# A graph layer with gathered rows: work moved to other slots of the chunk, and another split of the last chunk

## What was changed

Within the chunk, `edge_clips`, layer norm's `moments` and `edge_spans` move on VectorE from behind group 3 to behind group 4, `edge_sums` from behind group 4 to behind group 5, and `normalize` from behind group 5 to behind the embedding. On ScalarE the squares follow the last silu, the Gaussians come ahead of the norms, and layer norm's square root is last. The DMA queue asks for `ln_in` and `old_sum` ahead of the loads of a later chunk. The last chunk's 17 tiles are split 9 and 8 over the two halves (they were 14 and 3), which makes five groups of it where there were seven. The violation test's reductions run in the last chunk but one, and the flags are read ahead of the wait for the last window's store.

```diff
...
 CHUNKS = -(-EDGE_TILES // V)
-LAST_B = EDGE_TILES - (CHUNKS - 1) * V - T
+LAST_TILES = EDGE_TILES - (CHUNKS - 1) * V
+LAST_B = LAST_TILES // 2
+LAST_A = LAST_TILES - LAST_B
 WINDOW = 64
...
-            return 16 * LOADS_PER * (k + 1) + (16 if at == CHUNKS - 1 else 0)
-        def sub_rows(b_tiles):
-            return ((0, 0, T), (WINDOW, T, b_tiles))
+            return 16 * LOADS_PER * (k + 1) + (48 if at == CHUNKS - 1 else 0)
+        def sub_rows(at):
+            a, b = (LAST_A, LAST_B) if at == CHUNKS - 1 else (T, T)
+            return ((0, 0, a), (WINDOW, a, b))
...
-            return [v for v in range(g * GT, (g + 1) * GT)
-                    if at != CHUNKS - 1 or v % 2 == 0 or v // 2 < LAST_B]
+            return [v for v in range(g * GT, (g + 1) * GT) if at != CHUNKS - 1 or v < LAST_TILES]
+        def groups_of(at):
+            return GROUPS if at != CHUNKS - 1 else -(-LAST_TILES // GT)
...
                 c = 2 * k + b
-                b_tiles = LAST_B if at == CHUNKS - 1 else T
                 if from_chunk(at, 2):
...
                 done = rows_loaded[b]
-                for p0, t0, n in sub_rows(b_tiles):
+                for p0, t0, n in sub_rows(at):
                     first = c * V + t0
...
                 with nc.allow_non_contiguous_dma(reason="one receiver to every partition"):
-                    for s in range(2):
-                        sub0 = dst_flat[:, bass.ds(c * CHUNK + s * SUB, 1)]
+                    for s, (p0, t0, n) in enumerate(sub_rows(at)):
+                        sub0 = dst_flat[:, bass.ds(c * CHUNK + t0 * P, 1)]
                         sp.dma_start(base[b][s * WINDOW:(s + 1) * WINDOW, 0:1],
...
                 else:
-                    edges = EDGES - c * CHUNK
-                    whole, rest = edges // GROUP, edges % GROUP
-                    r = r_flat[c * CHUNK:c * CHUNK + whole * GROUP].rearrange("(g j) -> g j", g=whole)
-                    sp.dma_start(r_in[b][0:whole, :], r).then_inc(done, 16)
-                    r = r_flat[c * CHUNK + whole * GROUP:EDGES].rearrange("(a j) -> a j", a=1)
-                    sp.dma_start(r_in[b][whole:whole + 1, 0:rest], r).then_inc(done, 16)
+                    for g0, t0, n in ((0, 0, LAST_A), (8, LAST_A, LAST_B)):
+                        first, whole, rest = c * CHUNK + t0 * P, n * P // GROUP, n * P % GROUP
+                        r = r_flat[first:first + whole * GROUP].rearrange("(g j) -> g j", g=whole)
+                        sp.dma_start(r_in[b][g0:g0 + whole, :], r).then_inc(done, 16)
+                        r = r_flat[first + whole * GROUP:first + n * P].rearrange("(a j) -> a j", a=1)
+                        sp.dma_start(r_in[b][g0 + whole:g0 + whole + 1, 0:rest], r).then_inc(done, 16)
...
                 first_node = sp.value_load(dst_flat[0:1, bass.ds(c * CHUNK, 1)], min_val=0, max_val=NODES - 1)
-                if has_next(at, 3):
-                    load_rows(*after(k, b, 3), None if at is None else at + 3)
                 if from_chunk(at, 1):
...
                 sp.dma_start(old_sum[:, :], window).then_inc(window_read, 16)
+                if has_next(at, 3):
+                    load_rows(*after(k, b, 3), None if at is None else at + 3)
                 if norms:
...
-            sp.wait_ge(window_saved, 16 * CHUNKS)
             for b in range(2):
...
             sp.wait_ge(flag_ready, 1)
-            with sp.If(sp.value_load(flag[0:1, 0:1], min_val=0, max_val=P) > 0):
+            edges_again = sp.value_load(flag[0:1, 0:1], min_val=0, max_val=P)
+            norms_again = sp.value_load(flag[0:1, 1:2], min_val=0, max_val=P)
+            sp.wait_ge(window_saved, 16 * CHUNKS)
+            with sp.If(edges_again > 0):
                 sp.dma_start(node_sum[0:NODES, :].rearrange("n f -> (n f)").rearrange("(a b) -> a b", a=P),
...
                     sp.sem_inc(tile_done, 1)
-            with sp.If(sp.value_load(flag[0:1, 1:2], min_val=0, max_val=P) > 0):
+            with sp.If(norms_again > 0):
                 with sp.Fori(0, EARLY) as i:
...
                 pool.wait_ge(idx_ready, c + 1)
-                for g in range(GROUPS):
+                for g in range(groups_of(at)):
                     if from_chunk(at, 2) and g in (0, 4):
...
                         pe.wait_ge(win_copied, c)
-                every = [v for i in range(GROUPS) for v in tiles_of(at, i)]
+                every = [v for i in range(groups_of(at)) for v in tiles_of(at, i)]
                 ends = [max(v for v in every if v % 2 == s) for s in range(2)]
...
-                edge_weights(k, b, at, 5)
+                if at != CHUNKS - 1:
+                    edge_weights(k, b, at, 5)
                 if has_next(at):
...
-                edge_weights(k, b, at, 6)
+                if at != CHUNKS - 1:
+                    edge_weights(k, b, at, 6)
                 if has_next(at):
...
                 sum_messages(k, b, at, 4)
-                if has_next(at):
-                    edge_weights(*nxt, at_next, 0)
+                if at == CHUNKS - 1:
+                    return
+                edge_weights(*nxt, at_next, 0)
                 sum_messages(k, b, at, 5)
-                if at == CHUNKS - 1:
+                edge_weights(*nxt, at_next, 1)
+                sum_messages(k, b, at, 6)
+                if at == CHUNKS - 2:
                     sum_flags()
-                if has_next(at):
-                    edge_weights(*nxt, at_next, 1)
-                sum_messages(k, b, at, 6)
...
-            def copy_windows(c):
-                act.wait_ge(msg_summed, GROUPS * (c + 1))
+            def copy_windows(c, at=None):
+                act.wait_ge(msg_summed, GROUPS * c + groups_of(at))
                 nc.scalar.activation(win_sb[:, :], win_ps[:, 0:MSG], ACT.Copy).then_inc(win_copied, 1)
...
                 if has_next(at):
-                    for n in range(2, 7):
+                    for n in range(2, 8):
                         silu(c + 1, nxt[1], n)
...
                     edge_squares(c + 2)
-                if has_next(at):
-                    silu(c + 1, nxt[1], 7)
-                if has_next(at, 2):
+                    gaussians(c + 2)
                     edge_norms(c + 2)
...
                     deviation(turn_ln, c - LAG)
-                if has_next(at, 2):
-                    gaussians(c + 2)
...
             each_chunk(act, chunk)
-            copy_windows(CHUNKS - 1)
+            copy_windows(CHUNKS - 1, CHUNKS - 1)
             copy_placed(CHUNKS - 1)
...
                 full = at != CHUNKS - 1
-                for p0, n in ((0, P),) if full else ((0, T), (WINDOW, LAST_B)):
+                for p0, n in ((0, P),) if full else ((0, LAST_A), (WINDOW, LAST_B)):
                     p = slice(p0, p0 + n)
...
                 dve.wait_ge(span_step, c + 1)
-                for p0, n in ((0, P),) if full else ((0, T), (WINDOW, LAST_B)):
+                for p0, n in ((0, P),) if full else ((0, LAST_A), (WINDOW, LAST_B)):
                     p = slice(p0, p0 + n)
...
                 messages(k, b, at, 3)
+                messages(k, b, at, 4)
                 if has_next(at, 2):
...
                     edge_spans(*far, at_far)
-                messages(k, b, at, 4)
-                if has_next(at, 2):
-                    edge_sums(*far, at_far)
-                if at == CHUNKS - 1:
+                if at == CHUNKS - 2:
                     flags()
-                messages(k, b, at, 5)
+                if at != CHUNKS - 1:
+                    messages(k, b, at, 5)
+                    if has_next(at, 2):
+                        edge_sums(*far, at_far)
+                    messages(k, b, at, 6)
+                    if has_next(at, 2):
+                        edge_embedding(*far, at_far)
                 if norms:
                     normalize(ln_in[b], ln_out[b], turn_ln, c - LAG)
-                messages(k, b, at, 6)
-                if has_next(at, 2):
-                    edge_embedding(*far, at_far)
                 if at == CHUNKS - 1:
...
```

More of the change, by code:

```diff
@@ L40 @@
 TAIL = NODE_TILES - EARLY
-assert GT == 4 and 2 * LAST_B < V and CHUNKS % 2 == 0 and NODE_GROUPS % RING == 0 and LAG % 2 == 0
+assert GT == 4 and -(-LAST_TILES // GT) == 5 and 0 <= LAST_A - LAST_B <= 1 and LAST_A < T and CHUNKS % 2 == 0 and NODE_GROUPS % RING == 0 and LAG % 2 == 0
 def spread(ap, axis, n):
```

## What the kernel has to compute

```python
rhat = edge_vec / (jnp.linalg.norm(edge_vec, axis=-1, keepdims=True) + 1e-12)
Y1 = SQ3 * rhat
emb = _radial_embedding(edge_length)              # 8 Gaussians of the clipped length
h = jax.nn.silu(emb @ mlp_w0 + mlp_b0)
h = jax.nn.silu(h @ mlp_w1 + mlp_b1)
w = (h @ mlp_w2 + mlp_b2).reshape(-1, 4, MUL)
ss, vv = xs[senders], xv[senders]                 # projected node features
m0 = w[:, 0] * ss
m1 = w[:, 1][:, :, None] * ss[:, :, None] * Y1[:, None, :]
m2 = w[:, 2][:, :, None] * vv
m3 = w[:, 3] * (jnp.einsum('emc,ec->em', vv, Y1) / SQ3)
msg = jax.ops.segment_sum([m0, m3 | m1, m2], receivers)
x = _layernorm(x + (msg @ W_out) / 8 / 16)        # W_out0 for scalars, W_out1 for vectors
```

## Where the time went without the edit

| what | before |
|---|---|
| median of three runs | 4000.12 us (3994.87 to 4001.27) |
| profiled execution, its own time | 3998.63 us |
| span of its profile | 3996.9 us |
| busy: TensorE, VectorE, ScalarE, GpSimd | 3023.7, 2633.0, 1225.3, 2954.0 us |
| mean granted TensorE clock | 0.892 |
| VectorE, the six operations of one group of messages, mean | 542, 415, 545, 581, 541, 278 ns |
| landing of layer norm's rows `ln_in`, median from issue | 1.9 us |

### Profiler output for the unedited kernel

The page is one execution under the profiler, slowest core; times in us unless marked ns, Lnnn a source line. Parts: engine busy times, 40 slices in busy tenths (PEclk is TensorE's granted clock), DMA queues, the critical chain, the costliest instruction groups (busy, mean ns, idle before and its releaser), DMA issues. The chain is left out here.

```text
span 3996.9 us, 61706 instructions
## 1 busy us (share of the span) xinstructions
PE 3023.7 (76%) x15117; PEld 1982.2 (50%) x15396; DVE 2633.0 (66%) x7411; ACT 1225.3 (31%) x2031; POOL 2954.0 (74%) x3141
## 2 busy tenths in 40 slices
PE   6877777777777777777777777777777777777777
PEld 5545444445544445444445444545544455444454
DVE  4766666666666666666666666666666666666667
ACT  3332332323332323333323333323333323332322
POOL 3777777777777777777777777777777777777774
PEclk8999899889888888888889888889888889888888
DMA  7222222222222222222222222222222222222221
GB/s 222 60 59 58 59 58 62 62 63 63 61 62 63 63 63 63 61 62 63 63 62 63 61 62 63 62 63 63 61 62 63 63 63 62 61 61 63 62 62 48
DMA packets 244263, 262.14 MB, mean 66 GB/s; under 512 B 103844, under 2 KB 194105, under 8 KB 244105
## 3 DMA queue, kind: packets, MB, share of 16 engines
q0 software_dynamic: 100000, 205.00, 18.9%
q1 hardware_dynamic: 131318, 50.39, 4.9%
q10 hardware_dynamic: 12914, 6.40, 0.6%
HBM read 241.29 MB, written 26.61 MB: 67 GB/s over the span
## 5 line engine op out<-in xcount | busy, mean ns | idle before, releaser
L533 POOL DMA_INDIRECT rows<-projected,idx x3125 | 2949.4, 944 | 991.5 <-issue 945.1
L864 ACT ACTIVATE h<-hid_ps,bias 128x448 f32<-128x448 f32 x896 | 567.3, 633 | 2182.1 <-PE hid_ps L641 1656.5
L658 PE MATMUL w_ps<-w_diag,h 128*128 128x256 f32 x3136 | 917.8, 420 | 106.1 <-DVE place L1097 46.7
L674 PE MATMUL win_ps<-msg,one_hot 128*64 128x256 f32 x6250 | 927.5, 420 | 2.2 <-DVE msg L1127 2.2
L654 PE MATMUL w_ps<-b_rows,ones_bf 128*128 128x512 bf16 x505 | 220.9, 437 | 826.5 <-DVE msg L1127 826.3
L658 PEld LDWEIGHTS w_ps<-w_diag,h 128*128 128x128 f32 x3136 | 672.7, 215 | 95.7 <-issue 0.3
L674 PEld LDWEIGHTS win_ps<-msg,one_hot 128*64 128x64 f32 x6250 | 407.5, 146 | 551.9 <-issue 375.3
L654 PEld LDWEIGHTS w_ps<-b_rows,ones_bf 128*128 128x128 bf16 x784 | 76.5, 98 | 1194.1 <-DVE msg L1127 785.1
L1113 DVE TENSOR_TENSOR dot<-rows,unit_ps 128x384 f32<-128x384 f32 x784 | 424.8, 542 | 172.6 <-DMA rows<-projected,idx 168.6
L641 PE MATMUL hid_ps<-h,w_diag 128*128 128x448 f32 x896 | 456.5, 616 | 0.0
L1121 DVE TENSOR_REDUCE dot_sum<-dot 128x128 f32<-128x384 f32 x784 | 455.2, 581 | 0.0
(11 more groups left out here) (115 smaller groups left out, 2161.6 us busy)
## 6 DMA issues: line engine op xcount, KB each, us to landing
rows<-projected,idx POOLq DMA_INDIRECT x3125
old_sum<-node_sum SPq DMA_DIRECT2D x112, 64.0 KB
node_sum<-new_sum SPq DMA_DIRECT2D x112, 64.0 KB
ln_in<-node_sum SPq DMA_DIRECT2D x98, 64.0 KB, 1.9
node_sum<-in_x SPq DMA_DIRECT2D x1, 6250.0 KB, 22.8
out_nodes<-ln_out SPq DMA_DIRECT2D x97, 64.0 KB
x_ring<-in_x ACTq DMA_DIRECT2D x24, 256.0 KB, 4.1
projected<-proj SPq DMA_DIRECT2D x24, 256.0 KB, 4.3
```

What stands on the lines that cost most here:

```text
L533: pool.indirect_dma_start(rows[b][g][:, v - g * GT, :], None, table[:, :], bass.IndirectOffsetOnAxis(ap=idx[b][:, v:v + 1], axis=0))\
L658: last = nc.tensor.matmul(bank[:, 2 * P * j:2 * P * (j + 1)], h2[b][:, t * P:(t + 1) * P], w2_diag[:, :], start=False, stop=j == 1)
L674: last = nc.tensor.matmul(win_ps[s * WINDOW:(s + 1) * WINDOW, 0:MSG], one_hot[b][:, v, :], msg[g][:, v - g * GT, 0:MSG], start=v < 2, stop ...
L864: nc.scalar.activation(to[:, i * HCOL:(i + 1) * HCOL], hid_ps[n % 2][:, 0:HCOL], ACT.Silu, bias=bias01[:, layer:layer + 1]).then_inc(hid_c ...
```

## A guess before measuring

GpSimd's gathers were taken to bound the kernel. Last messages end at 3967.6, plus 16 to the end gives 3983.6, less 8 of GpSimd's waits 3975.6, plus 3.2 for median over span: 3979 us, range 3968 to 3989.

## On the chip

About level: a run takes 0.48% less time than it did.

The changed kernel took 3980.3 us (median of six, 3978.5 to 3982.22) against 4000.4 us: a ratio of 0.9952, 95% interval 0.9939 to 0.9965. A second set of runs gave 3980.37 against 4000.3, again 0.9952 (0.9938 to 0.9965). The profiled execution took 3978.5 us, its span is 3976.7 us.

The account below looks back on a forecast made before the run.

Parts of the forecast that it names:

- this lag and its price at the end: VectorE runs almost a chunk behind the gathers; paid at the end, last message 17 us after the last gather's start.
- The kernel is bound by GpSimd, and VectorE is close but off the path: Gathers follow at about 1.25 us, 3,125 making about 3,895 us; VectorE's chunk nearly fills the 34.9 us of 28 gathers.
- Most of VectorE's three waits: Inside VectorE's chunk, most of 456.4 + 317.0 + 304.3 us goes; VectorE catches up within a few chunks, then waits for rows.
- GpSimd gives back 8 us of waits for indices: In the chunks, GpSimd's waits for VectorE, 8.4 us for indices, go; 8 us is taken off the sum.
- VectorE stands ready at the last group: New last chunk, fifth group, one gather: its end 3962.7, landing about 2, messages under 2.9, giving 3967.6.
- From the last message to the end 17.1 us become 16: Kernel's end: with flags read ahead of the last store, 16 us are left instead of 17.1.
- ScalarE's new order as the way to lose: Loop through ScalarE: VectorE's chunk 35.3 us, 110 chunks cost 44 us against some 12 saved, 4032; slower had 0.04.

Follow-up runs that it names:

- second run: The changed kernel unaltered, measured once more in a second set beside the kernel before and the moves alone: 3980.37 us against 4000.3.
- three other kernels: Kernel before with the queue's order alone, 3993.97 us; with the last chunk's split alone, 3992.04; changed kernel with the test back in the last chunk, 3990.7.

## Review

### Why the prediction was right on the time, and wrong on what bound the kernel

The time was put at 3979 us and is 3980.3. The main cause of the gain: in the kernel before, VectorE needed 35.28 us for a chunk and GpSimd's 28 gathers 34.97, so VectorE fell behind by 0.31 us a chunk until it was most of a chunk late, and its last message started 18.06 us after the last gather; the moves take VectorE's waits away, it keeps up, and the last message starts 5.94 us after the last gather. With the moves within the chunk alone (pieces of VectorE's and ScalarE's work in other slots, and layer norm's rows requested ahead of ten other requests), the kernel took 3984.15 us where the changed one took 3980.37 and before 4000.3: 16.2 of the 19.9 us. The prediction had this lag and its price at the end right, and it is the main term of its sum.

- *The kernel is bound by GpSimd, and VectorE is close but off the path.* Wrong for the kernel before. GpSimd was busy nearly without gaps almost to the end, but only since it had two chunks of buffers to run ahead in; the loop that set the time was VectorE's, with its waits, 0.31 us longer, and from 850 us to its last message VectorE never waited for gathered rows. The prediction took a chunk of VectorE as nearly 34.9 us and did not follow one operation over many chunks, where VectorE's `place`, at the 8th gather of its chunk in chunk 16, ran at the 27th in chunk 103. It is right for the kernel after: VectorE waits 1199.7 us for rows there.
- *Most of VectorE's three waits, for layer norm's rows, the square root and the transposed lengths, will go.* Right: 456.4, 317.0 and 304.3 us became 4.6, 0.8 and 15.4. The runs showed that it takes less than the whole set of moves: with the request for layer norm's rows put ahead of ten other requests, and nothing else, they fell to 8.5, 3.7 and 35.2.
- *GpSimd gives back 8 us of waits for indices.* Mis-sized: the stretch from the first to the last gather became 3.4 us shorter. The 8.4 us of waits were 23 intervals of 0.37 us on average, and 0.30 us of issue stands between any two gathers anyway, so most of them were never there to be had.
- *VectorE stands ready at the last group.* Right in effect: predicted 4.9 us from the last gather's end to the last message's end, measured 5.3 (3958.19 to 3963.46). The last group waited for the group ahead of it, and that one for its rows, which were used 2.5 us after their gather's start (3.6 in the changed kernel's second run). The Trainium skill, page "Perfetto Trace Analysis", section "DMA Instruction — SWDGE (GPSIMD)", says that such a record ends when the descriptors are made and not when the data have moved; the trace agrees, the record is 0.95 us long and the rows were used 1.6 us behind its end.
- *From the last message to the end 17.1 us become 16, by the flags read ahead of the last store.* Too little credit: 13.5 in the profiled execution and 14.9 in the second run. The flags gave 1.3 us (3.63 us from the last store to the request before, 2.30 after), close to what was assumed. Left out was that the new last group has one tile in place of two: TensorE's last sum took 1.97 us before and 1.11 in the second run, both at a granted clock of 0.50. The other 1.4 us of the profiled execution are TensorE's clock, 1.00 there. The last sum and the last store of the kernel before:

```profile
3980.15 1.97 PE L674 MATMUL win_ps<-msg,one_hot 128*64 128x256 f32 x4 [0.79 <-DVE msg L1127]
...
3985.86 0.35 SPq L429 DMA_DIRECT2D node_sum<-new_sum  x1
```

- *ScalarE's new order as the way to lose: VectorE waits for the norms behind the moved squares until its chunk is 35.3 us.* Did not happen: VectorE waited for the norms 4 times, 4.1 us in all, and before 2 times, 2.6 us; for the squares 4 times, 7.6 us, and before once, 1.6 us.

The sum came out right because errors met: 4.6 us too much for GpSimd's waits, against 2.5 us too little at the end and 1.1 us by which the first gather started earlier. That it came within 1.3 us is luck: the clock of the last matmuls alone moves the end by 1.4 us, and longer gathers, which other executions had, move the total by 8.

### What to carry to other kernels

When two engines look equally full, take one operation that runs once an iteration on each and follow its distance over many iterations: a loop that is 1% longer than its partner's leaves hardly a wait on the partner (8.4 us of GpSimd's here), but the distance grows, and the end of the kernel pays for it. Order the requests on a DMA queue by when their data are needed: with the request for layer norm's rows put ahead of ten others, and nothing else, the stretch from the last gather to the last message fell from 18.06 to 10.16 us, and the whole change brought it to 5.94. And where a part of a change is to be priced at a few microseconds, cut both timelines at the same events before comparing times: here gathers of another length moved the total by 8 us and hid a part, the test's place with the flags, that was worth 2.8.

### What the runs showed of the hardware that was not expected

- The kernel with the moves within the chunk alone had gathers of 944 ns in its profiled execution, at 3983.19 us; ten other executions of it took 3990.6 to 3992.7, which fits longer gathers, though none of them was traced. In three other kernels, traced in that set, gathers took 946 ns and came every 1.2511 to 1.2514 us, against 1.2486 to 1.2489 in the shorter kind. Over 3,124 gathers that is 8 us. No run shows what decides it. The second set, with short times only, ran on another chip; as the first set had one short execution too, the chip alone does not decide it. The kernel before had nearly the same median in both sets, 4000.4 and 4000.3 us; that fits a kernel whose pace VectorE sets, and with the last chunk's new split alone VectorE's chunk was 35.31 us beside long gathers, but no trace of the kernel before with long gathers was taken.
- TensorE's clock at the very end differs from run to run of the changed kernel. Windows of both runs over the last window's placing and projecting (length, busy time of TensorE, its weight loads, VectorE, ScalarE and GpSimd, then granted clock, DMA share, GB/s), first the profiled one, then the second:

```profile
3964.70:3966.70 2.00, 1.42 (x8) 1.04 (x8) 0.38 (x3) 0.38 (x1) 0.00 (x0) 1.00 0.11 33
```

```profile
3965.60:3968.60 3.00, 2.44 (x8) 1.85 (x8) 0.02 (x1) 0.40 (x2) 0.00 (x0) 0.50 0.07 22
```

The eight matmuls that place and project the last window took 1.42 us at 1.00, the level of 2.4 GHz, and 2.44 us at 0.50, 1.2 GHz; in the kernel before they took 2.44 us too. In the second run TensorE had stood still 2.11 us and again 1.26 us for messages just before; in the profiled one it had summed from 3959.66 on with no such idle time but 0.19 us. From the last message to the request that makes 6.12 us against 7.50.
